# Banded attention: 20 more tokens for GpSimd in a group's first 24 steps, and the value copies on ScalarE

**Profiler page.** One profiled execution on the slowest core, in us unless ns is written; L12 is line 12 of the kernel. 1 busy time (PEld: TensorE's weight loads), 2 busy tenths in 40 slices (PEclk: granted clock), 3 DMA queues, 4 the chain that ended last, 5 costly groups with the idle time before them and its releaser, 6 DMA issues. The chain is left out here.

```text
span 3491.4 us, 63399 instructions
## 1 busy us (share of the span) xinstructions
PE 2807.7 (80%) x22143; PEld 2023.7 (58%) x22143; DVE 2639.5 (76%) x4925; ACT 1692.3 (48%) x1742; POOL 1736.8 (50%) x1061
## 2 busy tenths in 40 slices
PE   4399999779889499999758977687877778766599
PEld 4399999656666399999637941232322323222498
DVE  7478778667777478778676667799998999888565
ACT  1033332223222133332232249999998999997132
POOL 4433333323332233333361049898997989995100
PEclk9999999879899699999858989999998999998799
DMA  5355555310110355555431000032130230313200
GB/s 206 129 180 171 183 178 169 124 31 29 40 37 22 103 178 171 183 177 168 132 92 36 0 31 1 13 67 61 26 73 18 63 67 19 73 39 74 65 25 25
DMA packets 241201, 303.79 MB, mean 87 GB/s; under 512 B 99012, under 2 KB 203752, under 8 KB 234984
## 3 DMA queue, kind: packets, MB, share of 16 engines
q1 hardware_dynamic: 214972, 246.06, 23.8%
q0 software_dynamic: 19456, 53.77, 4.6%
q10 hardware_dynamic: 6576, 1.37, 0.2%
HBM read 224.57 MB, written 72.37 MB: 85 GB/s over the span
## 5 line engine op out<-in xcount | busy, mean ns | idle before, releaser
L2207 ACT ACTIVATE window_pair<-window_pair,tables_offset 128x2048 f32<-128x2048 f32 x512 | 985.2, 1998 | 21.1 <-DVE window_pair L2317 16.1
L2119 PE MATMUL window_pW<-window_pair,tables_reduce 128*32 128x512 f32 x4096 | 556.8, 627 | 173.7 <-ACT window_pair L2207 140.3
L2317 DVE TENSOR_TENSOR window_pair<-window_feat,window_pB 128x1008 f32<-128x1008 f32 x512 | 607.1, 1194 | 53.6 <-PE window_pW L2119 52.7
L73 POOL TENSOR_TENSOR moe_experts_w2l<-moe_experts_w2s,moe_experts_w2h 128x2048 fp32r<-128x2048 f32 x64 | 294.5, 4602 | 581.4 <-DVE moe_experts_w2h L68 581.4
L2255 POOL TENSOR_TENSOR window_pair<-window_feat 128x1040 f32<-128x1040 f32 x256 | 512.6, 2023 | 77.6 <-PE window_pW L2119 77.4
L2255 POOL TENSOR_TENSOR window_pair<-window_feat_off,window_feat 128x1040 f32<-128x1040 f32 x256 | 515.5, 2034 | 39.1 <-PE window_pW L2119 25.9
L692 ACT ACTIVATE moe_experts_h<-moe_experts_pH,moe_experts_b1T 128x308 f32<-128x308 f32 x512 | 255.7, 518 | 422.1 <-PE moe_experts_pH L82 387.9
L68 DVE CAST moe_experts_hTh<-moe_experts_h 128x256 fp32r<-128x256 f32 x512 | 222.7, 435 | 195.3 <-ACT moe_experts_h L692 195.2
L80 PE MATMUL moe_experts_pH<-moe_experts_xTh,moe_experts_w1h 128*128 128x308 f32 x1024 | 318.9, 311 | 15.3 <-DVE moe_experts_xTl L73 15.3
L2119 PEld LDWEIGHTS window_pW<-window_pair,tables_reduce 128*32 128x32 f32 x4096 | 90.1, 110 | 388.8 <-ACT window_pair L2207 237.5
L81 PE MATMUL moe_experts_pH<-moe_experts_xTl,moe_experts_w1h 128*128 128x308 f32 x1024 | 311.8, 304 | 0.0
(11 more groups left out here) (346 smaller groups left out, 6081.4 us busy)
## 6 DMA issues: line engine op xcount, KB each, us to landing
moe_experts_w1s<-in_L_ffn_w_dram SPq DMA_DIRECT2D x64, 1024.0 KB, 5.0
moe_experts_w2s<-in_L_ffn_w_dram SPq DMA_DIRECT2D x64, 1024.0 KB, 5.4
window_wide<-window_band SPq DMA_DIRECT2D x64, 512.0 KB, 6.2
moe_experts_xr<-xe SPq DMA_DIRECT2D x64, 256.0 KB
ye<-moe_experts_yo POOLq DMA_DIRECT2D x64, 256.0 KB, 4.2
window_band<-window_prob SPq DMA_DIRECT2D x32, 512.0 KB, 4.4
xe<-moe_route_zeros SPq DMA_DIRECT2D x9, 1024.0 KB, 16.2
moe_experts_b2s<-in_L_ffn_b_dram SPq DMA_DIRECT2D x64, 128.0 KB, 3.8
```

The costliest lines, as they stand in the source:

```text
L73: return eng.tensor_tensor(low, whole, high.bitcast(F32), ALU.subtract)
L2119: last = nc.tensor.matmul(pW[q * FT:(q + 1) * FT, b, :], wt["reduce"][:, k].rearrange("p two h k -> p (two h k)"), pair[st % RING][:, q, : ...
L2207: nc.scalar.activation(pair[st % RING][:], pair[st % RING][:], ACT.Gelu, bias=wt["offset"][:, st:st + 1]).then_inc(s["gelu_ready"], 1)
L2317: nc.vector.tensor_tensor(pair[st % RING][:, :, 0:DVE_TOKENS].rearrange("p (b q) t -> p b q t", q=HALF), feat[p][:, :, st + 1:st + 1 + DVE ...
```

**Starting point.**

| | before |
|---|---|
| time, median of three | 3487.4 us |
| profiled execution's own time | 3493.01 us |
| its span in the profile | 3491.4 us |
| TensorE busy | 2807.7 us (80%) |
| VectorE busy | 2639.5 us (76%) |
| ScalarE busy | 1692.3 us (48%) |
| GpSimd busy | 1736.8 us (50%) |
| first and last start of the banded attention's reductions | 2069.7 us and 3199.6 us |

**Reference program.**

```python
disp = (x @ W_disp.T)                      # 16 heads x 16 features
strain = disp_win - disp[:, :, :, None, :] # 64 window positions for every token
fused = strain @ strain_fused_w.T + strain_fused_b
bond_logits = (gelu(bond_feats + pos_feat) @ bond_out_w.T)[..., 0]
damage = jax.nn.sigmoid((gelu(damage_feats) @ damage_out_w.T)[..., 0] + damage_out_b)
weights = jax.nn.softmax(bond_logits - damage * 10.0 + causal_mask, axis=-1)
out = jnp.einsum('bhtw,bhtwd->bhtd', weights, val_win)   # val = x @ W_val.T
return out.transpose(...) @ c_proj_w.T
```

**Change tried.** GpSimd takes tokens 232 to 511 in steps 0 to 23 of every group and, as before, tokens 252 to 511 in the other 40. The second copy of the features, which GpSimd reads where the first would be at an odd place, begins 20 tokens earlier, so it is 20 columns longer. The four copies of the values go from VectorE to ScalarE, where they stand after the Gelu of steps 5 to 8.

```diff
-    DVE_TOKENS = 252
+    DVE_TOKENS, DVE_EARLY, EARLY = 252, 232, 6 * KW
-    SOFT, EXPS, PROB, WIDE, TAKE = 2 * KW, 5 * KW + 2, 7 * KW, W // 2, 2 * KW + 2
+    SOFT, EXPS, PROB, WIDE, TAKE = 2 * KW, 5 * KW + 2, 7 * KW, W // 2, KW + 1
-        SHIFT = DVE_TOKENS - 2
+        SHIFT = DVE_EARLY - 2
+        def dve_tokens(st):
+            return DVE_EARLY if st < EARLY else DVE_TOKENS
...
@@ block.scalar, after the Gelu and the tanh of a step @@
+                    if main and TAKE <= st < TAKE + GT:
+                        j = st - TAKE
+                        if j == 0:
+                            act.wait_ge(s["o_in_psum"], after(GT * (g - 1) - 1))
+                            act.wait_ge(s["shifted"], landed(g - 1, 3))
+                        act.wait_ge(s["v_in_psum"], after(GT * g + j))
+                        nc.scalar.activation(val[p][:, j, :], pA[:, j % 2, 0:D], ACT.Copy).then_inc(s["v_ready"], 1)
...
@@ block.gpsimd @@
-                        cols = slice(st + 1 + DVE_TOKENS, st + 1 + GW)
+                        own = dve_tokens(st)
+                        cols = slice(st + 1 + own, st + 1 + GW)
...
-                            pair[st % RING][:, :, DVE_TOKENS:GW], later,
-                            feat[p][:, :, W + DVE_TOKENS:W + GW], ALU.subtract).then_inc(s["diff_pool"], 1)
+                            pair[st % RING][:, :, own:GW], later,
+                            feat[p][:, :, W + own:W + GW], ALU.subtract).then_inc(s["diff_pool"], 1)
...
@@ block.vector @@
+                        own = dve_tokens(st)
...
-                            pair[st % RING][:, :, 0:DVE_TOKENS].rearrange("p (b q) t -> p b q t", q=HALF),
-                            feat[p][:, :, st + 1:st + 1 + DVE_TOKENS].rearrange("p (b q) t -> p b q t", q=HALF),
-                            base, ALU.subtract).then_inc(s["diff_dve"], 1)
+                            pair[st % RING][:, :, 0:own].rearrange("p (b q) t -> p b q t", q=HALF),
+                            feat[p][:, :, st + 1:st + 1 + own].rearrange("p (b q) t -> p b q t", q=HALF),
+                            base[:, :, :, 0:own], ALU.subtract).then_inc(s["diff_dve"], 1)
...
-                    if main and TAKE <= st < TAKE + GT:
-                        j = st - TAKE
...
-                        nc.vector.tensor_copy(val[p][:, j, :], pA[:, j % 2, 0:D]).then_inc(s["v_ready"], 1)
```

More of the change, by code:

```diff
@@ L2188, in _ @@
         def _(act):
-            for n in ("xnT_ready", "gelu_ready", "tanh_ready", "exp_ready"):
+            for n in ("xnT_ready", "gelu_ready", "tanh_ready", "exp_ready", "v_ready"):
                 act.sem_inc(s[n], LEAD)
@@ L2272, in _ @@
             nc.vector.memset(pair[RING - 1][:], 0.0).then_inc(s["zeros_ready"], 1)
-            for n in ("xn_ready", "f_ready", "oT_ready", "v_ready", "base_ready", "diff_dve", "flat_ready", "logit_ready", "soft_step", "prob_step",
+            for n in ("xn_ready", "f_ready", "oT_ready", "base_ready", "diff_dve", "flat_ready", "logit_ready", "soft_step", "prob_step",
                       "a_ready", "y_added"):
```

**Outcome.** Run time went up by 0.75%.

The changed kernel takes 3514.6 us (median of four, 3509.64 to 3517.85) against 3486.88 us of the kernel before, a ratio of 1.0075 (95% interval 1.0061 to 1.0089): slower by 27.7 us. Its profiled execution took 3509.64 us, with a span of 3508.0 us. The profiled execution of the kernel before had a span of 3491.4 us, so the two traces are 16.6 us apart: the attention is 22.8 us longer in the second, and the rest, which the change does not touch, happens to be 6.2 us shorter.

A forecast was written before the change was run, and what follows sets the result against it. VectorE's order of work was taken as the limit early, ScalarE later. Per group, 3.9 us less ScalarE idle time minus 1.9 us more work saves 2.0 us; seven groups give 14 us off 3487.4, or 3473 us, range 3454 to 3490.

The forecast's parts named there:

- the price of the copies: In each group's early steps, ScalarE gains four value copies of at most 467 ns each, 1.9 us per group.
- VectorE's spared time as a gain: In each group's early steps, 3.9 us less work on VectorE cuts ScalarE's idle time by about 3.9 us.
- GpSimd comes close to setting the pace: In a group's first 24 steps GpSimd's subtraction grows from 2034 to 2190 ns, 3.7 us against 5.05 us idle.
- The rival named in the prediction: Early steps: GpSimd's idle time is no reserve, its 3.7 us delay the Gelus, some 3510 us; chance of slower 0.12.
- ScalarE sets the pace of the later steps: In a group's later steps ScalarE is the limit, busy for 86.68 of 88 us.

**Why the prediction was wrong.**

**The main cause.** The change makes the kernel 27.7 us slower (3486.88 to 3514.6 us, ratio 1.0075) because ScalarE's copies of the values, after the Gelus of steps 5 to 8 of each group, wait for TensorE in the middle of ScalarE's Gelus: there are 39.6 us of idle time ahead of the copies. Part of that takes the place of the old wait ahead of the tanh, which fell from 49.8 to 24.1 us; over the attention ScalarE's idle time grew by 12.2 us and its work by 10.6. With the same copies at the same places, reading data that is already in SBUF (the values themselves left out), the kernel took 1.0002 of the time before (0.9993 to 1.0012). The handshake with TensorE (the copies' wait for it, and to a small part its wait for them) is thus the loss, about 0.73% or 25 us, and the copies' own work is not.

**How the wait costs.** TensorE is late in steps 5 to 9 of a group: at step 5 its transposes wait for VectorE's copy of the sums (2.36 us in the group shown), and behind them queue the reductions, the values and a projection of 1.89 us. In the kernel before ScalarE runs past this: it does the four Gelus of steps 8 to 11 in one go (7.67 us) while TensorE catches up, and meets the lateness once, 2.70 us, at the tanh of step 11. In the changed kernel the copy after step 6 waits 3.61 us, and the Gelu of step 7 stands behind it. Its tile was ready: VectorE's half was done at 2503.45 us; GpSimd had begun steps 7 and 8 at 2504.92 us and needs 2.15 us for one, so its half was there by about 2507.1; and ScalarE was free at 2508.75, but the Gelu started at 2512.64. From the tanh of step 3 to that of step 7 went 12.64 us instead of 8.98. The Trainium skill, in "PSUM — Partial Sum Buffer", section "Engine vs sequencer instructions", says that ScalarE's queue is strictly first in, first out; the trace agrees, with those 3.9 us in which a Gelu whose tile was ready did not start.

**The step that failed most: the price of the copies.** The prediction charged ScalarE with the copies' duration, at most 467 ns each and 1.9 us per group, and with no wait. The duration was in range, 383 ns, and it costs nothing, as it fits into idle time: with the copies reading from SBUF, so that they wait for nothing, ScalarE was busy 10.5 us longer than before and idle 10.8 us less. What was left out, on which engine's product a copy waits and what stands behind it, was the loss of some 25 us.

**The second step that failed: VectorE's spared time as a gain.** The prediction took 3.9 us of VectorE's work per group as 3.9 us less idle time on ScalarE. With the new split of tokens, and the copies of the values left out altogether, the kernel took 1.0000 of the time before. The term was too large: VectorE was busy for 22.8 us less in the attention (984.2 to 961.4 us), 2.9 us per group, among other things because 20 tokens fewer saved 78 ns of a subtraction (1194 to 1116 ns) and not 95. And most of it did not reach ScalarE: VectorE waited 96.6 us instead of 84.9 for the tanh and 60.0 instead of 52.7 for ring buffers, 19.0 us more. In the early steps VectorE's sums feed TensorE's transposes, these the tanh, and the tanh VectorE's next logits; less work on one engine of that ring mostly became its wait for the next. In the early parts of the six groups from the third on (from the tanh after a group's last step to the table load ahead of the exponentials in the next) VectorE worked 14.6 us less (295.8 to 281.2 us), and these parts were 5.2 us shorter, 321.1 to 315.9, or 0.9 us per group. The start of the attention, up to the first such table load, was 5.8 us longer (182.0 to 187.8) and took that back. The little that was won goes with the split and not with the copies: with the split alone, and VectorE copying the values as before, VectorE worked 7.5 us less in these six parts (288.2 us) and they were 7.4 us shorter (313.7); leaving the copies out as well took 7.0 us more from VectorE and shortened them no further. The Trainium skill, in "Perfetto Trace Analysis", section "Optimizing Scalar/DVE Operations", says that giving work to ScalarE may make sense if VectorE is saturated. Here VectorE was busy 49.9 of 53.7 us in an early part and the move still lost, so a high busy share alone did not show that VectorE was the limit.

**What the split of tokens does.** The prediction said that GpSimd comes close to setting the pace but does not reach it. That held in the middle groups: ScalarE waits 5.8 us for GpSimd's tiles in the changed kernel, 5.0 before, and GpSimd's early subtraction takes 2.18 us, where 2.19 was forecast. It did not hold at the start, which the prediction counted as nothing. In the first group, where VectorE has no other group to finish, four Gelus and a tanh took 7.94 us before (2082.93 to 2090.87) and, with the split alone, 8.53 us (2084.24 to 2092.77), the pace of GpSimd's larger tile (4.27 us for two). GpSimd also masks the first tile's logits in the second group, and VectorE waits 8.2 us for that instead of 6.4. With the split alone the start, up to the first table load, is 4.3 us longer (182.0 to 186.3), against 7.4 us won in the later early parts (321.1 to 313.7); in the timed runs the split alone is neutral, 1.0000.

**The rival named in the prediction** was that GpSimd's larger share delays the Gelus. It had the sign and nearly the time (some 3510 us), but not the cause, so its number came near by luck: the new split alone leaves the time where it was.

**What held.** ScalarE sets the pace of the later steps: from the exponentials' table load to the tanh after the last step they take 627.3 us in both kernels, summed over seven groups. In the traces all of the loss lies outside these, at the start (9.0 us) and in the early parts (13.8 us).

**What stays open.** Which link of the ring holds the early steps once the copies are out of it was not isolated. With the copies placed later, after steps 9 and 10, the kernel still took 15 us more than before (ratio 1.0049), and the copies still waited 22.4 us; a place at which they wait for nothing and still hold the values was not tried. Nor was a split that leaves the first groups as they were, which might keep the gain of the later ones without the 4.3 us lost at the start.

**What to carry to other kernels.**

Before an instruction is moved to another engine, ask what it waits for and what is queued behind it there: 32 copies of 0.38 us that wait for a lagging engine cost some 25 us, about twice their own time, on the engine that sets the pace, while the same copies without the wait were free. When several engines feed each other in a ring a few steps long, a high busy share of one of them does not show that it is the limit; take its work away in a run of its own before counting on the gain. A new split of work is to be costed in the first pass too, where the other engines carry less and the one that got more may set the pace.

**What the runs showed that was not expected.**

Thirty-two copies with 12.9 us of busy time on the engine that sets the pace left the time where it was (ratio 1.0002), since ScalarE's idle time fell by 10.8 us. And taking 22.8 us of work from VectorE, which is busy for 93% of an early part (49.91 of 53.71 us), left it where it was too (ratio 1.0000): the early parts became shorter by 5.2 us and the start of the attention longer by 5.8.
